# Window attention block: spatial attention on pairs of windows, a conv in place-major pixel order, one set of small operations for two normalisations

### What is the reference?

```python
def _L0_conv_ref(x, ...):                       # on 8x8 windows
    qkv = einsum('oi,bihw->bohw', qkv_w, xw) + qkv_b          # 96 -> 288
    qkv = depthwise_conv3x3(qkv, dw_w) + dw_b                 # padded in the window
    q, k, v = split(qkv); q = q * hd**-0.5; q, k = unit norm over the 64 pixels
    attn_ch = softmax(einsum('bhcn,bhdn->bhcd', q, k) * temperature)
    attn_sp = softmax(einsum('bhcn,bhcm->bhnm', q, k) + rel_bias)
    out = einsum('bhcd,bhdn->bhcn', attn_ch, v)
    out = einsum('bhcn,bhnm->bhcm', out, attn_sp)
    return proj_w @ out + proj_b

x = x + _L0_conv_ref(_ln_c(x), ...)             # normalised over channels
t = tokens(x)
t = t + ffn(_ln_t(t))                           # 96 -> 384 -> 96, relu, values rounded to fp8/fp16
x = from_tokens(t)
```

### What was edited?

- Windows go in pairs: two windows lie on the 128 partitions of the scores (64 pixels of q each), and the two heads of a pair lie side by side in 128 columns. `kn` is moved by 6 DMAs into `kx`, which is zero where the other head is. q and k stay fp32; the copies to halves, the stack and its 15 DMAs per slot are gone.
- The bias is one matmul per bank, with high and low half in one operand on 128 rows.
- v is turned two windows at a time, and p times v runs on 64 rows instead of 128, into two banks.
- The pixels of the conv are ordered row, column, window instead of window, row, column; ScalarE writes q and k back in window order as it reads them out, GpSimd does so for v.
- The small operations of both layer normalisations run once on a shared tile.
- The moves of the thirds of the conv's input are issued by SyncE instead of GpSimd.

```diff
-            def guess(i, u):
+            def guess(u):
+                i = sides(u)
+                after_set(act, "lnvar", u)
+                nc.scalar.activation(ln_log[:, i, :], ln_var[:, i, :], ACT.Ln).then_inc(done["lnlog"], 1)
+                after_set(act, "lnlog", u)
+                nc.scalar.activation(ln_y[:, i, :], ln_log[:, i, :], ACT.Exp, scale=-0.5).then_inc(done["lny"], 1)
...
             def evacuate(u, j, dst, sq_half, name, sq_name, sum_name):
 
-                nc.scalar.activation(dst[:, u % 2, :], conv_ps[j][0:C, :], ACT.Copy,
+                nc.scalar.activation(placed(dst[:, u % 2, :]), by_place(conv_ps[j][0:C, :]), ACT.Copy,
                                      scale=unscale[0:C, j:j + 1]).then_inc(done[name], 1)
...
+            def part_heads(n):
+
+                after(sp, "kn", n)
+                after(sp, "sp", n - 2, PAIRS)
+                for h in range(HEADS):
+                    rows_h = slice(h * HD, (h + 1) * HD)
+                    sp.dma_start(kx[rows_h, n % 2, :, h % 2, :], per_window(kn[rows_h, :])).then_inc(s_kx[n % 2], 16)
...
+            def variances(u):
+
+                i = sides(u)
+                after(dve, "mv1", u, NQ)
+                after(dve, "mv2", u - LAG, NQ)
+                nc.vector.tensor_tensor(ln_var[:, i, :], ln_mv[:, i, :, 1], eps[:, i, :], ALU.add)\
+                  .then_inc(done["lnvar"], 1)
...
                 for k in range(first, last + 1):
...
-                    dst = grid(conv_ps[j][:, :])[:, :, r0:r1, c0:c1]
+
+                    def grid(ap, dr, dc):
+                        rows = ap.rearrange("p (r m) -> p r m", m=ROW)
+                        return rows[:, r0 + dr:r1 + dr, (c0 + dc) * NW:(c1 + dc) * NW]
+
+                    dst = grid(conv_ps[j][:, :], 0, 0)
...
-            def scores(s, r):
+            def scores(s):
 
                 for w in range(NW):
-                    last = mm(wide_ps[:, r, w * NP:(w + 1) * NP], stack[:, s % 2, r, w * 2 * NP:(w + 1) * 2 * NP],
-                              stack[:, s % 2, r, QW + w * NP:QW + (w + 1) * NP], start=False, stop=(w == NW - 1))
-                last.then_inc(done["sp"], 1)
+                    half, col = w % 2 * NP, w // 2 * 2 * NP
+                    for r in range(PAIRS):
+                        ch = slice(r * PC, (r + 1) * PC)
+                        last = mm(wide_ps[half:half + NP, r, col:col + 2 * NP], qn[ch, s % 2, w * NP:(w + 1) * NP],
+                                  kx[ch, s % 2, w, :, :].rearrange("p a n -> p (a n)"),
+                                  start=False, stop=(w >= NW - 2))
+                        if w == NW - 1:
+                            last.then_inc(done["sp"], 1)
 
             def biases(s):
...
                 for r in range(PAIRS):
-                    for half in (rel_hi, rel_lo):
-                        mm(per_window(wide_ps[:, r, :]), ident16[:, :],
-                           half[:, r, :].unsqueeze(1).to_broadcast([128, NW, NP]),
-                           start=(half is rel_hi), stop=False)
+                    mm(wide_ps[:, r, :].rearrange("p (w n) -> p w n", n=2 * NP),
+                       fold16[:, :, :].rearrange("p h n -> p (h n)"),
+                       rel_both[:, 2 * r:2 * r + 2, :].rearrange("p a n -> p (a n)").unsqueeze(1)
+                       .to_broadcast([128, NW // 2, 2 * NP]), start=True, stop=False)
 
             def weigh_v(m):
 
-                after(pe, "vz", m)
+                after(pe, "vz", m, 2)
                 after_latest(pe, ("h16", m - 2), ("p_sp", m, PAIRS))
-                for w in range(NW):
-                    for r in range(PAIRS):
-                        last = mm(wide_ps[r * PC:(r + 1) * PC, 0, w * NP:(w + 1) * NP],
-                                  vz[:, w, r * PC:(r + 1) * PC], p_sp[:, m % 2, r, w, :], start=True, stop=True)
+                for w in range(NW // 2):
+                    for par in range(2):
+                        for r in range(PAIRS):
+                            for h in range(2):
+                                px = slice(h * NP, (h + 1) * NP)
+                                last = mm(wide_ps[r * PC:(r + 1) * PC, h, w * NP:(w + 1) * NP],
+                                          vz[px, w, par, r * PC:(r + 1) * PC], p_sp[px, m % 2, r, w, par, :],
+                                          start=(par == 0), stop=(par == 1))
                 last.then_inc(done["ups"], 1)
...
                 after(pe, "u_sb", s - 1)
                 biases(s)
-                pe.wait_ge(s_stack, 16 * STACKED * (s + 1))
-                for r in range(PAIRS):
-                    scores(s, r)
+                parted(pe, s)
+                after(pe, "qn", s)
+                scores(s)
...
-                after(pe, "v_twice", s)
-                for w in range(NW):
-                    last = mm(turn_ps[:, w // 4, (w % 4) * C:(w % 4 + 1) * C],
-                              v_twice[:, w, :, :].rearrange("p a n -> p (a n)"),
-                              ident[0:C, 0:C], start=True, stop=True, is_transpose=True)
-                last.then_inc(done["vps"], 1)
+                after(pe, "v_win", s)
+                to_pixels(turn_ps[:, 0, :], v_win).then_inc(done["vps"], 1)
```

More of the change, by code:

```diff
@@ L98, in metaformer_block_kernel @@
         b1_f, b2_f = sb("b1_f", [128, MT]), sb("b2_f", [C, 1])
[L99 to L104, removed]
+        rel_rows = sb("rel_rows", [128, HEADS, WS * SIDE])
+        rel_max = sb("rel_max", [128, HEADS])
+        rel_shift = sb("rel_shift", [128, HEADS, NP])
+        rel_hi = sb("rel_hi", [128, HEADS, NP], FP16)
+        rel_both = sb("rel_both", [128, HEADS, NP], FP16)
+        fold16 = sb("fold16", [128, 2, NP], FP16)
         rel_bias = rel_rows[:, :, :].rearrange("p r (a b) -> p r a b", b=SIDE)[:, :, ::-1, WS - 1::-1]
@@ L129, in metaformer_block_kernel @@
         qk_r = sb("qk_r", [C, 2, NW])
-        qn = sb("qn", [C, PX])
+        qn = sb("qn", [C, 2, PX])
         kn = sb("kn", [C, PX])
[L132 to L137, removed]
+        kx = sb("kx", [C, 2, NW, 2, NP])
         qT = sb("qT", [128, NW // 2, C])
         kT = sb("kT", [128, NW // 2, C])
[L140 to L144, removed]
+        p_sp = sb("p_sp", [128, 2, PAIRS, NW // 2, 2, NP])
+        z_sp = sb("z_sp", [128, PAIRS, NW // 2, 2])
+        rz_sp = sb("rz_sp", [128, PAIRS, NW // 2, 2])
+        vz = sb("vz", [128, NW // 2, 2, C])
         g_ch = sb("g_ch", [C, NW, PC])
@@ L204, in live, with after_set, sides @@
             return 0 <= unit < N
+        LAG = 5
+        def after_set(eng, name, u):
+            eng.wait_ge(done[name], u + 1)
+        def sides(u):
+            return slice(0 if live(u) else 1, 2 if live(u - LAG) else 1)
         PARTS = [STEPS[i] + 1 for i in range(3)]
@@ L211, in metaformer_block_kernel, with parted, by_place, placed @@
         THIRDS = 5
-        def grid(ap):
-            return ap.rearrange("p (w r c) -> p w r c", r=WS, c=WS)
+        PARTED = HEADS
+        def parted(eng, unit):
+            if 0 <= unit < N:
+                eng.wait_ge(s_kx[unit % 2], 16 * PARTED * (unit // 2 + 1))
+        ROW = WS * NW
+        def by_place(ap):
+            return ap.rearrange("p (n w) -> p n w", w=NW)
+        def placed(ap):
+            return ap.rearrange("p (w n) -> p n w", n=NP)
         def per_window(ap):
@@ L248, in load_chan, with move_thirds @@
                     sp.dma_start(xc[:, u % CB, :], x_chan[u]).then_inc(s_xc[u % CB], 16)
-            q_cols, k_cols, all_cols = slice(0, QW), slice(QW, QW + PX), slice(0, QW + PX)
-            def move(n, name, per, group, src, src_cols, cols):
-                after(sp, name, n, per)
+            def part_heads(n):
+                after(sp, "kn", n)
                 after(sp, "sp", n - 2, PAIRS)
-                for r in range(PAIRS):
-                    sp.dma_start(stack[group * PC:(group + 1) * PC, n % 2, r, cols],
-                                 src[r * PC:(r + 1) * PC, src_cols]).then_inc(s_stack, 16)
+                for h in range(HEADS):
+                    rows_h = slice(h * HD, (h + 1) * HD)
+                    sp.dma_start(kx[rows_h, n % 2, :, h % 2, :], per_window(kn[rows_h, :])).then_inc(s_kx[n % 2], 16)
+            def move_thirds(a):
+                after(sp, "xh_hi", a)
+                side = a % 2
+                sp.dma_start(xa[C:128, side, :], xa[E:2 * E, side, :]).then_inc(s_thirds[side], 16)
+                sp.dma_start(xb[C:128, side, :], xa[0:E, side, :]).then_inc(s_thirds[side], 16)
+                for dy in STEPS:
+                    r0, r1 = max(0, -dy), WS - max(0, dy)
+                    sp.dma_start(xr[(dy + 1) * E:(dy + 2) * E, side, r0 * ROW:r1 * ROW],
+                                 xa[2 * E:C, side, (r0 + dy) * ROW:(r1 + dy) * ROW]).then_inc(s_thirds[side], 16)
             sp.dma_start(rows[:, :, :], conv_rows).then_inc(s_rows, 16)
@@ L264, in _ @@
             load_pix(1)
-            for par in range(2):
+            for half in range(2):
```

(115 more changed lines are left out.)

177 lines of the change are left out of this document (60 added, 117 removed).

### What did one profiled run look like?

How to read it: one execution, slowest core, us unless ns; L and a number is a source line. 1 busy time by engine, 2 the same in 40 slices (tenths; PEclk the granted TensorE clock), 3 DMA queues, 4 the chain that set the end, 5 groups by cost and what they waited for, 6 DMA issues and landing times.

```text
span 1398.7 us, 48542 instructions; the slowest of 8 cores (1390.8 to 1398.7 us)
## 1 busy us (share of the span) xinstructions
PE 1289.2 (92%) x16582; PEld 773.0 (55%) x16582; DVE 1213.7 (87%) x3498; ACT 1031.6 (74%) x1925; POOL 607.7 (43%) x1034
## 2 busy tenths in 40 slices
PE   0299999999999999999999999999999999999963
PEld 0046655565555555565556565656555556555541
DVE  1468999999999999999999999999999999999861
ACT  0166787778787877787878787878787878787843
POOL 0344444544454444444544444445444544444311
PEclk9999999999999999999999999999999999999965
DMA  1223333233323332333233323332332333323310
GB/s 57 79 57 87 83 92 86 74 86 93 82 74 87 90 82 76 88 90 85 74 88 90 84 73 90 86 86 75 88 90 78 80 89 90 84 68 78 80 39 18
DMA packets 81672, 110.95 MB, mean 79 GB/s; under 512 B 24401, under 2 KB 47153, under 8 KB 81329
## 3 DMA queue, kind: packets, MB, share of 16 engines
q1 hardware_dynamic: 70722, 96.29, 25.6%
q0 software_dynamic: 10464, 10.98, 3.7%
q10 hardware_dynamic: 240, 0.57, 0.1%
HBM read 27.07 MB, written 12.58 MB: 28 GB/s over the span
## 4 chain that ended last, share of the span: by engine, by line
PE 42%; issue 20%; DVE 20%; ACT 9%; DMA 4%; SPq 2%; DVEq 1%; ACTq 1%; POOL 0%; POOLq 0%
PE conv_ps L1037 8%; PE conv_ps L1038 7%; DMA dw_all<-dw_taps 3%; PE wide_ps L1081 3%; PE conv_ps L1040 3%; PE conv_ps L1051 2%; PE wide_ps L1121 2%; PE conv_ps L1065 2%; PE conv_ps L1149 2%; DVE hb L774 2%; PE wide_ps L1091 2%; SPq L257 2%; PE wide_ps L1141 2%; ACT hq L428 2%; DVE qk_ss L595 2%
## 5 line engine op out<-in xcount | busy, mean ns | idle before, releaser
L1037 PE MATMUL conv_ps<-xa,conv_a 128*128 128x448 f16 (+2 forms) x1152 | 419.6, 364 | 1.6 <-DVE xb L861 1.5
L1038 PE MATMUL conv_ps<-xb,conv_b 128*128 128x448 f16 (+2 forms) x1152 | 418.1, 363 | 0.7 <-issue 0.7
L966 POOL TENSOR_TENSOR o_sb<-x,fb 96x512 f32<-96x512 f32 x64 | 74.0, 1155 | 361.2 <-DVE fb L820 361.2
L1037 PEld LDWEIGHTS conv_ps<-xa,conv_a 128*128 128x128 f16 x1152 | 112.5, 98 | 89.8 <-issue 14.8
L987 POOL DMA_DIRECT2D xa<-xa x64 | 35.3, 552 | 288.2 <-ACT xa L467 288.2
L1038 PEld LDWEIGHTS conv_ps<-xb,conv_b 128*128 128x128 f16 x1152 | 113.4, 98 | 77.1 <-issue 3.3
L354 ACT ACTIVATE p_sp<-wide_ps 128x512 f32<-128x512 f32 x192 | 100.8, 597 | 56.4 <-PE wide_ps L1071 56.4
L428 ACT ACTIVATE hq<-hb 128x1536 fp8e5<-128x1536 f16 x64 | 95.0, 1484 | 64.0 <-DVE hb L774 64.0
L943 POOL TENSOR_SCALAR ln_xn<-xp,ln_r,ln_nb 128x96 f32<-128x96 f32 x256 | 110.9, 444 | 50.9 <-DVE ln_nb L589 50.9
L943 POOL TENSOR_SCALAR ln_xn<-x_pix,ln_r,ln_nb 128x96 f32<-128x96 f32 x256 | 104.9, 422 | 60.5 <-DVE ln_nb L589 60.5
L1065 PE MATMUL conv_ps<-mats,ln_xn 128*96 128x128 f32 x512 | 80.8, 281 | 43.3 <-POOL ln_xn L943 43.3
(11 more groups left out here) (126 smaller groups left out, 3094.9 us busy)
## 6 DMA issues: line engine op xcount, KB each, us to landing
stack<-qk_hi SPq DMA_DIRECT2D x192, 96.0 KB, 2.3
xp<-x_pix SPq DMA_DIRECT2D x64, 192.0 KB, 3.3
stack<-qk_hi SPq DMA_DIRECT2D x192, 64.0 KB, 2.2
xc<-x_chan SPq DMA_DIRECT2D x64, 192.0 KB, 2.5
stack<-qx_lo SPq DMA_DIRECT2D x192, 64.0 KB, 2.0
out<-o_sb SPq DMA_DIRECT2D x64, 192.0 KB, 2.6
stack<-qk_hi SPq DMA_DIRECT2D x192, 32.0 KB, 1.9
stack<-k_lo SPq DMA_DIRECT2D x192, 32.0 KB, 1.9
```

The lines of the kernel that those rows point to most:

```text
L1037: mm(dst, conv_a[:, dy + 1, cols(dx)], shifted(xa), start=(k == 0), stop=False)
L1038: mm(dst, conv_b[:, dy + 1, cols(dx)], shifted(xb), start=False, stop=False)
```

### What were the times without the change?

| what | before |
|---|---|
| median of 3 runs (lowest to highest) | 1398.84 us (1397.48 to 1399.57) |
| the profiled execution: its time, span of its slowest core | 1400.26 us, 1398.7 us |
| PE (TensorE matmul) busy | 1289.2 us, 92% |
| DVE (VectorE) busy | 1213.7 us, 87% |
| ACT (ScalarE) busy | 1031.6 us, 74% |
| POOL (GpSimd) busy | 607.7 us, 43% |
| 16 DMA engines, mean | 79 GB/s |

### What did the forecast say?

The prediction took a closed loop through TensorE, the network passes and ScalarE's read-out, 20.2 us a turn, to set the pace; 0.65 + 0.3 + 0.45 + 0.2 - 0.4 = 1.2 us in 64 turns, 77 us, gave 1,322 us (1,285 to 1,365).

### Did it help?

The edit cost 0.94% of the run time.

The changed kernel takes 1411.0 us (median of four runs) against 1398.9 us before: ratio 1.0094, 95% interval 1.006 to 1.0127. It is slower by 0.9%, clear of the noise but less than 2%; 1,322 us were predicted.

A forecast was written before the change was run, and what follows sets the result against it.

The forecast's parts named there:

- ScalarE's part of the sum: ScalarE loses three full-width copies and one of two pairs of small normalisation operations; half a microsecond lies before the read-out.
- the forecast saving: Half a microsecond of saved work before the read-out of the weighted sums.
- staying balanced: Half a microsecond saved before the read-out of the weighted sums balances what TensorE saves there.
- TensorE's sum: Per turn: 0.65 + 0.3 + 0.45 + 0.2 - 0.4 = 1.2 us saved, 77 us over 64 turns.
- 0.65 off for the bias: Three of six bias matmuls go; six took 1.29 us, so 0.65 us is saved.
- 0.3 for the transposes of v: Half of the transposes of v go, saving about 0.3 us of 0.82.
- 0.2 for a wait that closes: A wait of 0.26 us ahead of the hidden layer should close; counted as 0.2 us.
- 0.4 added by scores and weighing of v: Scores as 48 fp32 passes add 0.3 us; twice the instructions in weighing v add 0.1 us.
- The conv term: 28 conv matmuls of 392 columns, in runs of 56, save 0.7 us; 0.45 kept, about ten lying beside the network passes.
- The strongest other side: Score matmuls sharing output columns do not overlap: 5.1 us instead of 1.0, about 1,580 us; chance of slower 0.07.
- The closed loop: Weighted-sum read-out, bias matmuls 0.15 us later, TensorE to hidden layer, network passes, ScalarE to next read-out: 20.2 us a turn.

### Why was the prediction wrong?

**The main cause of the measured outcome is the strided write of q and k by ScalarE, with the supply of TensorE's instructions as a second loss that only shows in full once the first is gone.** With q and k reordered on the reading side instead, and nothing else altered, the changed kernel took 1367.1 us instead of 1411.0, so the write turned a gain of 32 us into a loss of 12. With the bursts of small matmuls spread as well, the same work took 1319 to 1323 us; with plain read-outs and half as many matmuls in the weighing of v, 1299.7 us.

- **The step that failed is ScalarE's part of the sum.** The prediction let ScalarE lose three full-width copies and a pair of small operations, half a microsecond of it before the read-out of the weighted sums, on which the bias matmuls wait. It counted what leaves ScalarE and had no term for what stays there in another form. The four read-outs of q, k and their squares keep their 512 elements; with the innermost write stepping 64 elements they took 1.11 to 1.18 us each instead of 0.68. They lie in the unbroken stretch that ends in the read-out of the weighted sums. From the start of `x_pix`, the first instruction after the network's last pass, to the end of that read-out this stretch took 7.09 us before and 8.09 after; with the reordering on the reading side it took 6.69, so the forecast saving was there (0.4 us) and the write ate it. Instead of staying balanced, TensorE's wait for the read-out opened: 43.5 us in 38 slots, where the kernel before had 1.4 us. Undone alone, the write gave 44 us back.
- **A cost that the prediction had no term for: instructions arrive in blocks.** The change made 288 instructions of TensorE, weight loads counted, follow each other in about 1.6 us (192 in the weighing of v, which had 96, and 96 in the channel scores). In 20 slots a block boundary lay where the next block was late, and TensorE stood still for about 2 us, 40.2 us in all, always at the same remainder modulo 256, give or take one. The proof is the order: spread over conv matmuls, the same instructions lost 8.5 us instead of 55. With 8 of these gaps TensorE's granted clock fell from its upper level to its lower one (2.4 to 1.2 GHz) for a stretch that cost about 1.56 us, some 12 us more; in the kernels with few or short gaps the slowest core's clock stayed at 1.00 through the steady stretch. The page "Runtime: NRT & Kernel Launch" of the Trainium skill, section "Instruction fetch mechanics", says that instructions come in 16 KiB blocks of 256 by a queue of the sequencer's own, and that the cost is mostly hidden. The trace agrees on the blocks (2.74 MB in 167 packets); the cost was hidden in the kernel before (one idle time of TensorE without a semaphore, 0.7 us) and is not here.
- **TensorE's sum had the right terms and came out too small, which the two losses hid.** Forecast, in us per slot: 0.65 off for the bias, 0.3 for the transposes of v, 0.45 for conv matmuls in longer runs, 0.2 for a wait that closes, 0.4 added by scores and weighing of v; 1.2 in all. Measured from start to start: 0.55, 0.33, 0.69 (28 conv matmuls at 0.02 to 0.03), 0.45 for waits that closed, 0.35 added; 1.7 in all. With neither loss a slot takes 18.27 us instead of 19.96, and the kernel with both losses out took 1299.7 us, not 1,322. The conv term had been cut from 0.7 to 0.45 because the network passes beside it would not get shorter. They did: 4.77 us before, from the start of the first to the end of the third, 4.12 after.
- **The strongest other side was wrong too.** The prediction feared that score matmuls which share output columns would not overlap, 5.1 us and 1,580 us in all. They overlapped: 48 instructions took 1.05 us.
- **The closed loop held, nearly.** The prediction read the 0.15 us between the read-out's end and the first bias matmul as part of a loop that sets the pace. With the strided write put alone into the kernel before, ScalarE's list up to the read-out grew by 1.58 us and the kernel took 1451.1 us, 0.8 us more per slot. The difference is time that other parts of the same loop gave up: the network passes 0.58 us, the wait ahead of the hidden layer 0.23.

The page "Advanced Engine Details and Errata" of the Trainium skill, section "SBUF Cachelines", says that an access which lands on another line of 16 bytes each time pays a penalty. ScalarE's write agrees: with 256 bytes between neighbours 1.11 to 1.18 us instead of 0.68. The same page, section "PSUM Cachelines", warns of patterns in PSUM that are not contiguous, for matmuls; ScalarE's strided read of PSUM cost nothing (0.67 us).

### What carries over to other kernels?

When a layout changes, look at each instruction that keeps its element count and ask on which side its innermost stride now lies: put a reordering on the read from PSUM and write SBUF in runs. When a matmul is cut into smaller ones, count the instructions that follow each other without a long one between them; in this kernel 288 in a row ran ahead of their supply, and putting long matmuls among them cured most of it without taking any away. A gap can cost more than its own length, where the granted clock falls after it. And two losses in one slot hide each other: undone singly (plain read-outs, half the matmuls in the weighing of v) they gave 45 and 29 us, together 111.

### What did the runs show that I had not expected?

VectorE's small operations can take as long as a GpSimd instruction that runs beside them. VectorE and GpSimd of the kernel after, timeline:

```profile
703.42 0.98 DVE L604 SCALAR_TENSOR_TENSOR qk_ta<-qk_y 96x16 f32<-96x16 f32 x1
...
717.95 1.14 DVE L576 TENSOR_TENSOR ln_tb<-ln_var,ln_ta 128x8 f32<-128x8 f32 x1
```

```profile
703.47 1.08 POOL L943 TENSOR_SCALAR v_win<-v_sb 96x512 f32<-96x512 f32 x1
...
717.91 1.15 POOL L951 TENSOR_TENSOR o_sb<-x,fb 96x512 f32<-96x512 f32 x1 [13.36 <-DVE fb L819]
```

Operations of 16 and 8 elements per partition end within 0.15 us of GpSimd's; the first took 0.23 us on average in the kernel before. The hidden bias, the middle one of the three network passes, goes the other way. It ran beside GpSimd's `k_lo` before; the change takes `k_lo` out. VectorE before, then after:

```profile
719.97 1.52 DVE L774 TENSOR_SCALAR hb<-h,b_f 128x512 f16<-128x512 f16 x3
```

```profile
712.00 0.86 DVE L777 TENSOR_SCALAR hb<-h,b_f 128x512 f16<-128x512 f16 x3
```

No run isolated this. With `k_lo` still there but begun 0.9 us ahead of the hidden bias instead of 0.3, in the kernel before with the strided write, the pass took 0.94 us. The pass lies in the loop that sets the pace; what its 0.66 us are worth there, no run shows. `v_win`, 512 elements written with a stride, also took 1.08 us where 1,024 in a row took 1.04.
